# Wide attention in phases of half the queries, with paired maxima products

## What was changed

The heads are written out instead of looped, and a head is worked in two phases of 1024 queries (32 phases in all, 16 key tiles each, in 8 steps of two key tiles). A score piece is now 128 keys and 512 queries in one of three single banks, with an exponential of 512 columns; the probabilities have a ring of six (before four). The context has one bank, everything else a ring of two double banks. A maxima entry is two products of 64 rows each, high part with high part, at row positions 0 and 64, into the two banks of one entry, reduced by VectorE in one operation over 1024 columns. One product turns the bounds of a phase, ScalarE copies them out, and two DMAs put them into the two rows. Values are projected for four heads at once. ScalarE, not VectorE, copies the second high part of the keys and the context. The value bias is taken through the output weights once at the start and added with the output bias. GpSimd no longer stages weights.

```diff
@@ def wide_attention(k, w): @@
+    NPH, STEPS = 2 * H, TT // 2
+    GROUPS, GH = P // HD, 4
+    SRING, PRING, CTXB, SLOTB = 3, 6, 3, 4
+    TH = HALF // P
+    NM, EARLY = 2 * TH, 4
+    NPIECE = 2 * TT
+    def entries_of(p):
+        h, b = divmod(p, 2)
+        for i in range(STEPS):
+            for j in (2 * i, 2 * i + 1):
+                q, m = (p + 1, EARLY + j) if EARLY + j < NM else (p + 2, EARLY + j - NM)
+                if q < NPH:
+                    yield i, ("v", "max", q, m)
+            if b == 0 and h + 1 < H and i < 2:
+                yield i, ("a", "qk", h + 1, i)
+            if b == 1 and i == 3 and h // GH + 1 < H // GH:
+                yield i, ("a", "value", h // GH + 1, h % GH)
+            if p and i == 2:
+                yield i, ("v", "sum", p - 1, 0)
+            if p and i == 5:
+                yield i, ("v", "out", p - 1, 0)
+            if p + 1 < NPH and i == 6:
+                yield i, ("a", "turn", p + 1, 0)
...
@@ GpSimd @@
+                for p in range(NPH):
+                    for t in range(1, TT):
+                        n = TT * p + t
+                        pool.wait_ge(exped.sem, exped.base + 2 * (n + 1))
...
+                        nc.gpsimd.tensor_tensor(acc[:, p % 2, :], so_far, pr[:, n % PRING, :], ALU.add).then_inc(summed.sem, 1)
@@ TensorE @@
+                def score(p, n):
+                    (h, b), (t, c) = divmod(p, 2), divmod(n, 2)
+                    index = p * NPIECE + n
+                    if index >= SRING:
+                        pe.wait_ge(exped.sem, exped.base + index - SRING + 1)
...
+                    out = ps[:, index % SRING, :]
+                    nc.tensor.matmul(out, kk[:, h % 2, t * P:(t + 1) * P], qq[:, h % 2, q], start=True, stop=False)
+                    nc.tensor.matmul(out, kh[:, h % 2, t * P:(t + 1) * P], ql[:, h % 2, q], start=False,
+                                     stop=True).then_inc(scored.sem, 1)
...
+                def project_v(g, i):
+                    out = slot(("a", "value", g, i))
+                    for n in range(4):
+                        t = 4 * i + n
+                        mm = nc.tensor.matmul(out[:, n // 2, (n % 2) * GH * HD:(n % 2 + 1) * GH * HD], XN[:, t * P:(t + 1) * P],
+                                              w["d_v"][:, g * GH * HD:(g + 1) * GH * HD], start=True, stop=True)
...
+                def maxima(p, j):
...
+                    nc.tensor.matmul(out[:, 0, :], qq[0:HD, h % 2, q], kh[0:HD, h % 2, chunk(2 * m)], start=True, stop=True,
+                                     tile_position=(0, 0))
+                    nc.tensor.matmul(out[:, 1, :], qq[HD:P, h % 2, q], kk[HD:P, h % 2, chunk(2 * m + 1)], start=True,
+                                     stop=True, tile_position=(HD, 0)).then_inc(given.sem, 1)
+                def turn(p):
+                    out = slot(("a", "turn", p, 0))
+                    pe.wait_ge(maxed.sem, maxed.base + 4 * (p + 1))
+                    nc.tensor.matmul(out[0:MAX_PARTS * TH, 0, 0:P], mparts[:, :, :].rearrange("p a t -> p (a t)"),
+                                     w["identh"][:, :], start=True, stop=True).then_inc(given.sem, 1)
...
+                for p in range(NPH):
+                    mine = list(entries_of(p))
+                    for i in range(STEPS):
+                        for n in range(4 * i, 4 * i + 4):
+                            score(p, n)
+                        for at, key in mine:
+                            if at == i and key[1] == "max":
+                                maxima(key[2], key[3])
+                        apply(p, 2 * i)
+                        for at, key in mine:
+                            if at == i and key[1] != "max":
+                                extra(key)
+                        apply(p, 2 * i + 1)
@@ ScalarE @@
+                        if c == 0 and t >= PRING:
+                            act.wait_ge(applied.sem, applied.base + t - PRING + 1)
+                            act.wait_ge(summed.sem, summed.base + adds(*divmod(t - PRING, TT)))
+                        nc.scalar.activation(pr[:, t % PRING, c * BANK:(c + 1) * BANK], ps[:, index % SRING, :], ACT.Exp,
+                                             scale=w["d_undo"][:, h:h + 1]).then_inc(exped.sem, 1)
@@ VectorE @@
+                def take_maximum(p, j):
+                    nc.vector.tensor_reduce(pmax[:, j:j + 1], take(("v", "max", p, j)), AX.XY, ALU.max).then_inc(took_v.sem, 1)
```

## The program it belongs to

```python
Q = jnp.einsum('btd,hkd->bthk', x, W_Q) + b_Q
K = jnp.einsum('btd,hkd->bthk', x, W_K) + b_K
V = jnp.einsum('btd,hkd->bthk', x, W_V) + b_V
scores = jnp.einsum('bqhk,bshk->bhqs', Q, K) / jnp.sqrt(jnp.asarray(d_head, x.dtype))
attn = jax.nn.softmax(scores, axis=-1)
out_h = jnp.einsum('bhqs,bshk->bqhk', attn, V)
return jnp.einsum('bqhk,hdk->bqd', out_h, W_O) + b_O
```

## Baseline

| what | value |
|---|---|
| median of 3 runs | 3778.53 us (3777.54 to 3788.09) |
| profiled execution, own time | 3784.01 us |
| its span | 3782.3 us |
| mean granted TensorE clock | 0.838 |
| busy over the span: TensorE, VectorE, ScalarE, GpSimd | 3203.7, 2715.9, 2129.9, 1554.3 us |

### Its profile

One profiled execution on the slowest core, in us unless ns is written; L12 is line 12 of the kernel. 1 busy time (PEld: TensorE's weight loads), 2 busy tenths in 40 slices (PEclk: granted clock), 3 DMA queues, 4 the chain that ended last, 5 costly groups with the idle time before them and its releaser, 6 DMA issues. The chain is left out here.

```text
span 3782.3 us, 49438 instructions
## 1 busy us (share of the span) xinstructions
PE 3203.7 (85%) x15231; PEld 1014.0 (27%) x15263; DVE 2715.9 (72%) x3691; ACT 2129.9 (56%) x3405; POOL 1554.3 (41%) x1381
## 2 busy tenths in 40 slices
PE   2899966399996688888866999999999999999996
PEld 1233323033332311111133233333333322333333
DVE  3888844577783399999974766776677666677775
ACT  1577754177674399999953344444444444444443
POOL 1356112011111000000012577777777777777772
PEclk7899987599997755555566899999999999999997
DMA  3122110211110211121100000000000000000000
GB/s 119 64 90 84 51 31 23 86 48 55 55 48 26 46 13 19 13 18 14 12 0 1 1 1 1 1 1 1 1 1 1 1 1 1 1 1 1 1 1 12
DMA packets 74652, 89.21 MB, mean 24 GB/s; under 512 B 47732, under 2 KB 57975, under 8 KB 73400
## 3 DMA queue, kind: packets, MB, share of 16 engines
q1 hardware_dynamic: 74392, 86.23, 9.1%
q0 software_dynamic: 32, 0.00, 0.0%
HBM read 67.97 MB, written 17.83 MB: 23 GB/s over the span
## 5 line engine op out<-in xcount | busy, mean ns | idle before, releaser
L1546 POOL TENSOR_TENSOR wi_acc<-wi_acc,wi_pr 128x1024 f32<-128x1024 f32 x448 | 1098.4, 2470 | 196.0 <-ACT wi_pr L1747 194.7
L1747 ACT ACTIVATE wi_pr<-ps,wi_undo 128x1024 f32<-128x1024 f32 x512 | 568.0, 1113 | 754.6 <-PE ps L1572 727.4
L1805 DVE TENSOR_REDUCE wi_pmax<-ps 128x1 f32<-128x512 f32 x1088 | 717.8, 688 | 250.7 <-PE ps L1606 244.3
L691 ACT ACTIVATE na_pr<-ps 128x512 f32<-128x512 f32 (+3 forms) x1280 | 602.7, 538 | 231.7 <-PE ps L575 184.9
L730 DVE TENSOR_REDUCE na_pmax<-ps 128x8 f32<-128x1024 f32 x480 | 568.2, 1219 | 136.2 <-PE ps L624 130.3
L1043 PE MATMUL ps<-di_qs,di_ks 72*128 72x512 bf16 x1024 | 529.0, 621 | 90.0 <-ACT ps L1071 27.8
L1054 DVE TENSOR_REDUCE di_m_head<-ps 128x1 f32<-128x1024 f32 x512 | 580.6, 1212 | 17.7 <-PE ps L1043 15.2
L1581 PE MATMUL ps<-wi_pr,wi_v 128*64 128x512 f32 x2048 | 566.6, 632 | 12.8 <-DVE wi_ou L1842 12.8
L1071 ACT ACTIVATE ps<-ps,di_m_head 128x1024 f32<-128x1024 f32 x512 | 557.1, 1088 | 28.2 <-DVE di_m_head L1054 28.2
L558 POOL TENSOR_SCALAR_AFFINE_SELECT na_pr<-na_pr 128x128 f32<-128x128 f32 x512 | 149.5, 292 | 701.3 <-ACT na_pr L691 701.2
L1606 PE MATMUL ps<-wi_kk,wi_qq 128*128 128x512 f16 x1088 | 375.5, 396 | 21.9 <-DVE wi_kk L1797 15.4
(11 more groups left out here) (271 smaller groups left out, 3009.8 us busy)
## 6 DMA issues: line engine op xcount, KB each, us to landing
q_parts<-na_qp SPq DMA_DIRECT2D x9, 512.0 KB, 3.8
k_parts<-na_kp SPq DMA_DIRECT2D x9, 512.0 KB, 4.1
na_qs<-q_parts SPq DMA_DIRECT2D x48, 96.0 KB
na_ks<-k_parts SPq DMA_DIRECT2D x48, 96.0 KB
bf_table<-f_up SPq DMA_DIRECT2D x9, 512.0 KB, 3.9
bf_table<-f_down SPq DMA_DIRECT2D x9, 512.0 KB, 4.9
di_qs<-dq_parts SPq DMA_DIRECT2D x144, 32.0 KB
di_ks<-dk_parts SPq DMA_DIRECT2D x144, 32.0 KB
```

Source lines behind the costliest of these rows:

```text
L691: nc.scalar.activation(pr[:, (h * TT + t) % PRING, q:q + m], ps[:, (h * NP + n) % SRING, 0:m], ACT.Exp).then_inc(exped.sem, 1)
L1546: nc.gpsimd.tensor_tensor(part, so_far, pr[:, n % RING, :], ALU.add).then_inc(summed.sem, 1 + (n == 3) * NH)
L1747: nc.scalar.activation(pr[:, n % RING, :], ps[:, slot(n):slot(n) + 2, :].rearrange("p a b -> p (a b)"), ACT.Exp, scale=undo[:, b:b + 1]).t ...
L1805: nc.vector.tensor_reduce(pmax[:, j:j + 1], take(e0 + j, first), AX.X, ALU.max).then_inc(took_v.sem, 1)
```

## A guess before measuring

TensorE was taken to set the pace of the wide attention. A half was to fall from 49.5 to 42 us, 7.5 us times 32, 240 us, plus some 15 us from the opening: 3525 us, between 3465 and 3615 us.

## Measured

Faster: a run takes 5.5% less time than it did.

The changed kernel takes 3572.81 us (3571.76 to 3585.94, 4 runs) where the kernel before took 3783.31 us beside it; the ratio is 0.9447, 95% interval 0.9412 to 0.9482. It is 210 us faster, 5.5%.

What follows compares the result with a forecast made beforehand.

Steps and rivals of the forecast that it cites:

- the 32 halves: Wide attention: each half falls from 49.5 to 42 us, 7.5 us times 32, 240 us in all.
- the opening: Before the wide attention: a shorter opening was to give some 15 us.
- The turning products' part: Wide attention: one turning product per half for eight takes away about 1 us, and VectorE's copies behind it.
- TensorE's busy time: Wide attention: TensorE's work was to fall from 46.3 to about 41 us per half.
- pairs run side by side: Maxima products of 64 rows were to run side by side, 3.5 us less of TensorE per half.
- The values: Value projection for four heads: 272 narrow products, 66 us, become 64 wide ones, estimated 35 us; 1 us per half.
- the waiting for maxima: Wide attention: 0.3 us of each 2.62 us piece was waiting for a bank from VectorE's reduction; most was to go.
- GpSimd just behind TensorE: Wide attention: GpSimd's 15 additions per half stay at 37.1 us, with handovers 38 to 39.5, against TensorE's about 41.
- the way to the other side: Scores in three single banks: 0.3 us handover wait on each of 1024 returns 307 us, near 3830 us; slower: chance 0.03.

## Afterwards

### Why the prediction was right, and where it was short

The forecast was 3525 us, 3465 to 3615 us, faster; the kernel took 3572.8 us. The direction and its main reason were right, the size was too large by 48 us, and some of that nearness is luck: the 32 halves (a half is the work on half the queries of one head) gave 174 us where 240 were forecast, and 21 us more than forecast at the opening and the end made up for a third of that.

The main cause of the gain is that TensorE sets the pace of the wide attention and was left with less work: 41.3 us busy per half instead of 46.2, at 94% busy both times; the halves gave 174 of the 211 us. The runs show two parts. With the two maxima products put back on the same rows alone the kernel took 32 us more, and 73 us more where GpSimd's additions had been cut as well, so that TensorE was the only limit. With the values projected by narrow products alone it took 24 us more. The turning products' part was read from the traces only: the products fell from 30.8 to 8.0 us in all, and before, their waits for VectorE were 36.6 us in 1100 us, about 1.6 us per half, and after none is listed there. No run tested this part, nor the opening and the end.

Point by point. That TensorE's busy time falls to about 41 us per half was right: 41.3. That pairs run side by side was right: their products start within 0.01 us, and two pairs are 0.22 us apart. The values were expected to fall from 66 to 35 us and fell to 31. The opening was mis-sized: 15 us expected, 28 measured, and the end gave another 8 that was not in the sum.

The step that failed is the waiting. Most of the waiting for maxima was to go, and a half was to take 42 us; it took 43.8 us. First, there was no such waiting to lose. The prediction took 0.3 us of each piece of 2.62 us as a wait for VectorE's reduction of the maxima; in the trace of the kernel before, a third maxima product stands there, 0.31 us ahead of the value product:

```profile
2640.53 0.38 PE L1606 MATMUL ps<-wi_kk,wi_qq 128*128 128x512 f16 x1
2640.84 1.08 PE L1581 MATMUL ps<-wi_pr,wi_v 128*64 128x512 f32 x4
```

No wait of TensorE for these reductions is listed in the 1100 us, before the change. What TensorE did wait for was the turning of the bounds, and that wait went. Second, a wait that the sum had put at nothing came in its place, 2.0 us per half: VectorE works out the bounds of the next half and only then adds the projected heads to the residual, and TensorE's next maxima pair needs that bank. The bounds are three operations on 8 columns. They take 0.17 us each when GpSimd's additions are cut, and up to 2.4 us beside the whole additions; with two of them long TensorE waits 2.89 us, with one 0.95 us. With those three operations left out, and all additions in place, the kernel took 3483.9 us, 89 us less, and a half 41.1 us: below the 42 expected. Turning the order of bounds and residual round saved 18 us, not clear of the noise, since the turning product then waited for the bounds instead.

The prediction put GpSimd just behind TensorE, by its pace: 15 additions of 37.1 us per half and their handovers. That pace was not the limit: without the bounds GpSimd was busy 179 of 200 us and TensorE still 196. GpSimd cost time all the same, through VectorE, in some of the operations that read and write SBUF only. The Trainium skill, page "SBUF — State Buffer", section "Who interferes with whom", says that GpSimd shares a pair of ports with VectorE under an exclusive lock, held for a whole instruction, and that on this chip a reduction stays out of it. The trace agrees: the reduction on the same small tile took 0.17 us each time, the scaling beside it either 0.17 or 2.2 us.

Of the 2.7 us per half that leaving out the bounds saved, 1.7 are idle time of TensorE (2.5 to 0.8 us) and 1.0 is busy time (41.3 to 40.3 us) for the same products, at a granted clock of 1.00 instead of 0.97 to 0.98. The forecast of the way to the other side, 0.3 us of waiting on each of 1024 scores, did not happen: of four scores in a step only the last starts late, by 0.06 to 0.11 us.

### What to carry to other kernels

When the engine that sets the pace is relieved, look for the short chain between two engines that its next step needs, and price its operations beside what runs at the same time, not by their size: three operations on 8 columns beside GpSimd's additions cost 89 us here. Two products of 64 rows in place of one of 128 are worth their time only as far as nothing else holds the engine: 73 us free, 32 us beside this wait. A wait that only moves when the order is turned round, as here, belongs to the chain and not to the order.

### What was not expected of the hardware

A long pause of TensorE cost more than its length. Timeline behind one of the 2.89 us waits in the changed kernel, and two windows at it (length, busy us of TensorE, its weight loads, VectorE, ScalarE and GpSimd, then the clock):

```profile
2655.40 0.39 PE L1601 MATMUL ps<-wi_kh,wi_qq 64*128 64x512 f16 x1 [2.89 <-DVE XT L1816]
...
2658.89 0.61 PE L1559 MATMUL ps<-wi_qq,wi_kk 128*128 128x512 f16 x1
2659.29 0.64 PE L1560 MATMUL ps<-wi_ql,wi_kh 66*128 66x512 f16 x1
2659.72 0.55 PE L1559 MATMUL ps<-wi_qq,wi_kk 128*128 128x512 f16 x1
2660.10 0.38 PE L1560 MATMUL ps<-wi_ql,wi_kh 66*128 66x512 f16 x1
```

```profile
2650.00:2655.40 5.40, 2.51 (x12) 0.71 (x10) 5.33 (x6) 2.42 (x4) 5.11 (x3) 1.00 0.01 2
2655.40:2660.30 4.90, 4.90 (x15) 1.21 (x16) 4.87 (x3) 0.60 (x2) 3.57 (x2) 0.65 0.00 1
```

After 2.89 us without a product the granted clock is 0.65 of full over the next 4.9 us: part of that time at 1.2 GHz instead of 2.4, where scores start 0.38 to 0.43 us apart instead of 0.22. After the short wait of the half before, 0.95 us, the clock stays at 1.00:

```profile
2609.61:2614.50 4.89, 4.89 (x23) 1.31 (x23) 2.25 (x3) 2.02 (x5) 3.84 (x3) 1.00 0.01 1
```

All 23 such waits between 2200 and 3200 us go one way or the other: over the 5 us after a long one the clock is 0.66, after a short one 1.00. Over the stage the clock is 0.97 to 0.98 with the waits and 1.00 with the operations on the bounds left out, and TensorE's busy time is 41.3 and 40.3 us per half for the same products. So about 1 us per half on average went this way, besides the 2.0 us of waiting itself.
